# Token-stationary projection, products and loads in another order, all low halves on TensorE, another tail

### Which function is being tuned?

```python
def _layernorm(x, axis=-1, eps=1e-05):
    m = jnp.mean(x, axis=axis, keepdims=True)
    v = jnp.var(x, axis=axis, keepdims=True)
    return (x - m) / jnp.sqrt(v + eps)

# _L0_attn_ref: T = 512 tokens, D = 128, STATE = 32
xn = _layernorm(x, ln_w, ln_b)
gamma = jax.nn.sigmoid(log_gamma)
a = gamma * jnp.tanh(jnp.einsum('btd,nd->btn', xn, Wa_w) + Wa_b)
a_hat = jnp.fft.fft(a, axis=-1)
mag = jnp.maximum(jnp.abs(a_hat), 1e-08)
a_hat = a_hat * jax.nn.sigmoid(2.0 * (1.0 - mag))
u = jnp.einsum('btd,nd->btn', xn, WB_w) + WB_b
u_hat = jnp.fft.fft(u, axis=-1)
_, h_hat = jax.lax.associative_scan(combine, (a_hat, u_hat), axis=1)   # a2*a1, a2*b1 + b2
h = jnp.real(jnp.fft.ifft(h_hat, axis=-1)).astype(x.dtype)
y = jnp.einsum('btn,dn->btd', h, WC_w) + WC_b + D_skip * x

# _L0_ffn_ref: 8 experts, the best 2 of each token, I = 256
t = x * jax.lax.rsqrt(ms + EPS) * norm_scale
logits = t @ gate_w + gate_b          # top 2, softmax over them -> w
h = _swiglu(t @ w1 + b1)              # for every expert
acc = acc + w[:, e] * (h @ w2 + b2)

# reference
x = x + _layernorm(_L0_attn_ref(_layernorm(x), ...))
x = x + _layernorm(_L0_ffn_ref(_layernorm(x), ...))
```

### What does the change do?

At the front `x`'s second half is the first load of ScalarE's queue and the first constants are the second load of SyncE's; SyncE starts the weights once both halves of `x` are there. The projection keeps the turned tokens as the stationary operand and gives tokens by outputs; VectorE scales it by the token's 1/deviation, and eight products with the identity turn it into `bank`, from where ScalarE and VectorE read a and u (before: a copy, four products that spread the scales over rows, two multiplications). The columns `DCOL`, which need `third_s`, come behind the Fourier products and `mixw`. The product that forms S is split in two. The low halves of experts 6 and 7 are formed on TensorE like the others, each low half at another place. The products of H go by part first, then by tile; the second half of z1 is turned before the third expert's first half instead of after it. In the expert loop the second layers follow by the list `SECONDS`; in the tail only expert 6 and expert 7 are left, by pairs of tiles, and all sums come before the final products.

```diff
@@ -263,16 +255,18 @@
-        XT, PAU, FOLD, RB, BETA, DCOL, MIXW, ZT = (0, 1), 2, 3, 4, 6, 1, 0, 1
-        AHAT, UHAT, Y = (5, 7), 6, (4, 5, 6, 7)
-        LOW = (2, 3)
+        XT, PAU, FOLD, AU, BETA, DCOL, MIXW, ZT = (0, 1), (2, 3), 3, (4, 5), 6, 4, 0, 1
+        AHAT, UHAT, Y = (7, 1), 6, (4, 5, 6, 7)
+        LOW = (3, 2)
         Z1T, MISC, Y2 = (0, 6), 7, (6, 7)
         LAST = (0, 1, 2, 3)
         RING = (2, 3, 4, 5, 0, 1)
         SPLIT = 3
-        FORMED = 6
-        WARM = (5, 2, 4)
+        WARM = (6, 4, 5)
+
+        ROUTED = 3
+        SECONDS = {3: (0,), 4: (1, 2), 5: (3,), 6: (4,), 7: (5,)}
         PAIRS = 2
         PT = TT // PAIRS
@@ -315,7 +309,14 @@
             return bank[:, Y[j], 0:D]
         def y2_tile(e, j):
-            return bank[:, Y2[e % 2], j * D:(j + 1) * D]
+            to = Y2[e % 2] if e < NE - 2 else Y2[j // PT]
+            return bank[:, to, j * D:(j + 1) * D]
+
+        def acc_count(e, j):
+
+            if e < NE - 1:
+                return TT * e + j + 1
+            return TT * (NE - 1) + (j // PT) * 2 * PT + (PT if e == NE else 0) + j % PT + 1
         def last_tile(j):
             return bank[:, LAST[j], 0:D]
@@ -325,8 +326,10 @@
         @block.sync
         def _(sp):
+            sp.dma_start(X[:, tiles(0), :], x[pair_cols(0), :].rearrange(by_tile, p=P)).then_inc(x_in[0], 16)
+            sp.dma_start(first_s[:], first).then_inc(first_in, 16)
             for i in range(PAIRS):
-                sp.dma_start(X[:, tiles(i), :], x[pair_cols(i), :].rearrange(by_tile, p=P)).then_inc(x_in[i], 16)
+                sp.wait_ge(x_in[i], 16)
             for e in range(NE // 2):
                 sp.dma_start(w1_s[:, 2 * e:2 * e + 2, :], w1[:, 2 * e:2 * e + 2, :]).then_inc(w1_in[e], 16)
             sp.dma_start(w2_s[:], w2).then_inc(w2_in, 16)
@@ -388,7 +391,7 @@
         @block.scalar
         def _(act):
-            act.dma_start(first_s[:], first).then_inc(first_in, 16)
+            act.dma_start(X[:, tiles(1), :], x[pair_cols(1), :].rearrange(by_tile, p=P)).then_inc(x_in[1], 16)
             act.dma_start(second_s[:], second).then_inc(second_in, 16)
             act.dma_start(third_s[:], third).then_inc(third_in, 16)
@@ -410,14 +413,11 @@
             act.wait_ge(second_in, 16)
             act.wait_ge(gam_done, 1)
             act.activation(dftg[:], dft_flat, ACT.Identity, scale=gam[:, 0:1]).then_inc(dftg_done, 1)
-            act.wait_ge(proj_done, 1)
-            act.activation(au[:], bank[:, PAU, 0:2 * P].rearrange("p (k t) -> p k t", k=2),
-                           ACT.Identity).then_inc(au_done, 1)
-
-
-            act.wait_ge(scaled_done, 1)
+            act.wait_ge(turned_done, 1)
             act.wait_ge(beta_done, 1)
-            act.activation(aT[:].rearrange("p (l c) -> p c l", l=L), scaled[:, 0, :].rearrange("p (c l) -> p c l", l=L), ACT.Tanh, bias=beta[:, 0:1]).then_inc(a_done, 1)
+            act.activation(aT[:].rearrange("p (l c) -> p c l", l=L),
+                           bank[:, AU[0], 0:P].rearrange("p (c l) -> p c l", l=L), ACT.Tanh,
+                           bias=beta[:, 0:1]).then_inc(a_done, 1)
             act.activation(warm[:], two[:], ACT.Sqrt)
             for r in range(2):
@@ -453,21 +453,23 @@
             act.wait_ge(s_done, 1)
             act.activation(near[:].rearrange("p r (c l) -> p r l c", l=L), S[:, 0:2, :, :],
                            ACT.Identity).then_inc(near_done, 1)
+            w1_low(1)
             act.wait_ge(zT_ready, 1)
             act.wait_ge(dcol_done, 1)
             act.activation(skipT[:], bank[:, ZT, :], ACT.Identity, bias=dcol[:, 1:2],
                            scale=dcol[:, 0:1]).then_inc(skip_done, 1)
-            w1_low(1)
             w1_high(3)
+            w1_low(2)
+            w1_high(4)
+            w1_low(3)
+            w1_high(5)
             act.activation(warm[:], two[:], ACT.Silu)
-            w1_low(2)
-            w1_low(3)
-            w1_high(4)
-            w1_high(5)
             w1_low(4)
             w1_high(6)
+            w1_low(5)
             w1_high(7)
-            w1_low(5)
+            w1_low(6)
+            w1_low(7)
             act.wait_ge(z1T_done, 1)
@@ -558,29 +559,28 @@
                 stats(0, pair(i), lambda j: X[:, j, :])
                 dve.tensor_scalar(var[:, 0, 1, tiles(i)], mv[:, 0, tiles(i), 1], 1.0 + EPS, EPS * EPS, ALU.mult,
                                   ALU.add).then_inc(var_done[0], 1)
-                if i == 0:
-                    dve.wait_ge(beta_ready, 1)
-                    dve.tensor_tensor(beta[:], bank[:, BETA, 0:2], bab, ALU.add).then_inc(beta_done, 1)
-            for i in range(PAIRS):
+
+
+            def scale_proj(i):
                 dve.wait_ge(rs_done[0], i + 1)
+                dve.wait_ge(proj_done, i + 1)
                 for j in pair(i):
-                    dve.tensor_scalar(diag[:, j, :], ident, rs[:, 0, 1, j:j + 1], None,
-                                      ALU.mult).then_inc(diag_done, 1)
+                    dve.tensor_scalar(scaled[:, j, :, :].rearrange("p k n -> p (k n)"),
+                                      bank[:, PAU[i], j * 2 * NS:(j + 1) * 2 * NS], rs[:, 0, 1, j:j + 1], None,
+                                      ALU.mult).then_inc(scaled_done, 1)
+
+            scale_proj(0)
             dve.tensor_scalar(var[:, 0, 0, :], mv[:, 0, :, 1], EPS, None, ALU.add).then_inc(plain_done[0], 1)
             dve.tensor_scalar(nmean[:, 0, :], mv[:, 0, :, 0], -1.0, None, ALU.mult).then_inc(nmean_done, 1)
+            scale_proj(1)
+            dve.wait_ge(beta_ready, 1)
+            dve.tensor_tensor(beta[:], bank[:, BETA, 0:2], bab, ALU.add).then_inc(beta_done, 1)
             loose(dve.tensor_scalar(var[:, 1, 0, :], var[:, 0, 1, :], 1.0 + EPS, None, ALU.add))
-
-
-            dve.wait_ge(au_done, 1)
-            dve.wait_ge(rb_done, 1)
-            dve.tensor_tensor(scaled[:, 0, :], au[:, 0, :], bank[:, RB, 0:P], ALU.mult).then_inc(scaled_done, 1)
-            link(dve.tensor_tensor(scaled[:, 1, :], au[:, 1, :], bank[:, RB, 0:P], ALU.mult))
+            dve.wait_ge(turned_done, 2)
             dve.wait_ge(beta_done, 1)
             dve.tensor_scalar(uT[:].rearrange("p (l c) -> p c l", l=L),
-                              scaled[:, 1, :].rearrange("p (c l) -> p c l", l=L), beta[:, 1:2], None,
+                              bank[:, AU[1], 0:P].rearrange("p (c l) -> p c l", l=L), beta[:, 1:2], None,
                               ALU.add).then_inc(u_done, 1)
-            dve.wait_ge(dcol_ready, 1)
-            dve.tensor_copy(dcol[:], bank[:, DCOL, 0:2]).then_inc(dcol_done, 1)
             dve.wait_ge(sq_done, 2)
@@ -588,10 +588,17 @@
             for r in range(2):
                 loose(dve.tensor_copy(ahat[:, r, :], bank[:, AHAT[r], 0:P]))
             loose(dve.tensor_scalar(ahat[:, 2, :], bank[:, AHAT[1], 0:P], -1.0, None, ALU.mult))
+            dve.wait_ge(dcol_ready, 1)
+            dve.tensor_copy(dcol[:], bank[:, DCOL, 0:2]).then_inc(dcol_done, 1)
             settle()
             dve.wait_ge(gate_done, 1)
-            link(dve.tensor_tensor(S[:, 2:5, :, :].rearrange("p r l c -> p r (l c)"), ahat[:],
-                                   gate[:].rearrange("p (o m) -> p o m", o=1).to_broadcast([P, 3, P]), ALU.mult))
+            for pieces in (slice(0, 2), slice(2, L)):
+                c = slice(pieces.start * C, pieces.stop * C)
+                n = c.stop - c.start
+                loose(dve.tensor_tensor(S[:, 2:5, pieces, :].rearrange("p r l c -> p r (l c)"), ahat[:, :, c],
+                                        gate[:, c].rearrange("p (o m) -> p o m", o=1).to_broadcast([P, 3, n]),
+                                        ALU.mult))
+            settle(chain[0] - 1)
             dve.wait_ge(ucol_done, 1)
             E = K[:, :, 1:]
             for l in range(1, L):
@@ -754,7 +761,6 @@
             second_var(1)
             first_sum(1)
             second_norm(1)
-            hid_half(0, 0)
             dve.wait_ge(z1T_done, 2)
             dve.tensor_scalar(tT_hi[:, pair_cols(1)], bank[:, Z1T[1], 0:HALF], norm_scale, None,
                               ALU.mult).then_inc(thi_done[1], 1)
@@ -795,11 +801,6 @@
                                        ALU.mult))
                 dve.tensor_tensor(wts[:], oh[:, 0, :, :], oh[:, 1, :, :], ALU.add).then_inc(wts_done, 1)
-            def low_late(e):
-                dve.wait_ge(w1_round, e + 1)
-                dve.tensor_tensor(w1_lo[:, e, :], w1_s[:, e, :], w1_hi[:, e, :].bitcast(F32),
-                                  ALU.subtract).then_inc(lo_late, 1)
-
             def begin_sum():
                 dve.wait_ge(rs_plain[1], 1)
@@ -831,16 +832,12 @@
                         hid(e, pair_cols(i), evacs(whole_unit(e, 1, HB - 1)))
                 if e == 0:
                     route_weights()
-                if e == LAG - 1:
+                if e == SPLIT - 1:
                     residual()
-                    for late in range(FORMED, NE):
```

(170 more changed lines are left out.)

### What did one profiled run look like?

One profiled execution on the slowest core, in us unless ns is written; L12 is line 12 of the kernel. 1 busy time (PEld: TensorE's weight loads), 2 busy tenths in 40 slices (PEclk: granted clock), 3 DMA queues, 4 the chain that ended last, 5 costly groups with the idle time before them and its releaser, 6 DMA issues.

```text
span 83.8 us, 1287 instructions; the slowest of 8 cores (79.9 to 83.8 us)
## 1 busy us (share of the span) xinstructions
PE 64.9 (77%) x410; PEld 50.1 (60%) x410; DVE 57.9 (69%) x241; ACT 45.9 (55%) x93; POOL 12.0 (14%) x27
## 2 busy tenths in 40 slices
PE   4897029539697299799799999999999999889000
PEld 1265029424461254388599887698898989798000
DVE  1285201389998867598499999979385675959970
ACT  0844902999977306649986992391919284000510
POOL 5147110000000023311064000000000000000540
PEclk9999999999999965999999999999999999999985
DMA  0949999710000000000000000000000000000022
GB/s 20 236 112 190 309 315 375 298 60 0 4 8 0 0 0 0 0 0 4 0 0 8 4 0 0 0 0 0 0 0 0 8 0 0 0 0 0 0 63 63
DMA packets 2326, 4.35 MB, mean 52 GB/s; under 512 B 240, under 2 KB 1552, under 8 KB 2192
## 3 DMA queue, kind: packets, MB, share of 16 engines
q1 hardware_dynamic: 1744, 3.62, 14.6%
q10 hardware_dynamic: 576, 0.65, 2.9%
HBM read 4.01 MB, written 0.26 MB: 51 GB/s over the span
## 4 chain that ended last, share of the span: by engine, by line
PE 50%; DVE 22%; DMA 12%; ACT 7%; issue 4%; ACTq 1%; POOLq 1%; POOL 1%; DVEq 0%
DMA third_s<-in_third 12%; PE bank L1024 11%; PE bank L991 9%; PE bank L994 9%; PE bank L992 8%; PE bank L945 4%; DVE acc L813 3%; ACT glu L485 2%; ACT lin L486 2%; ACT L429 2%; PE bank L928 1%; PE bank L1062 1%; DVE q L629 1%; PE bank L921 1%; PE bank L962 1%
## 5 line engine op out<-in xcount | busy, mean ns | idle before, releaser
L485 ACT ACTIVATE glu<-bank,b1g 128x256 f32<-128x256 f32 (+1 forms) x22 | 12.0, 588 | 10.9 <-PE bank L994 10.9
L991 PE MATMUL bank<-tT_hi,w_hi 128*128 128x256 f32 (+1 forms) x44 | 15.3, 348 | 1.2 <-DVE tT_hi L759 0.6
L1024 PE MATMUL bank<-w_s,lin 128*128 128x128 f32 x128 | 15.3, 275 | 0.6 <-DVE acc L813 0.6
L1024 PEld LDWEIGHTS bank<-w_s,lin 128*128 128x128 f32 x128 | 15.1, 192 | 1.2 <-issue 0.7
L994 PE MATMUL bank<-tT_lo,w_hi 128*128 128x256 f32 (+1 forms) x44 | 14.8, 336 | 0.0
L992 PE MATMUL bank<-tT_hi,w_lo 128*128 128x256 f32 (+1 forms) x44 | 14.5, 330 | 0.0
L356 POOL TENSOR_TENSOR rs<-var,half 128x2 f32<-128x2 f32 (+1 forms) x9 | 6.2, 690 | 57.3 <-DVE var L857 33.2
L486 ACT ACTIVATE lin<-bank,b1l 128x256 f32<-128x256 f32 (+1 forms) x22 | 12.1, 592 | 0.0
L749 DVE SCALAR_TENSOR_TENSOR lin<-glu,lin 128x512 f32<-128x512 f32 (+1 forms) x12 | 10.4, 870 | 0.4
L991 PEld LDWEIGHTS bank<-tT_hi,w_hi 128*128 128x128 f32 x44 | 8.3, 188 | 3.2 <-issue 1.0
L813 DVE SCALAR_TENSOR_TENSOR acc<-bank,wts,acc 128x128 f32<-128x128 f32 x32 | 9.0, 343 | 1.2 <-PE bank L1024 1.2
(11 more groups left out here) (159 smaller groups left out, 92.5 us busy)
## 6 DMA issues: line engine op xcount, KB each, us to landing
w_s<-in_w SPq DMA_DIRECT2D x4, 512.0 KB, 11.4
w_s<-in_w SPq DMA_DIRECT2D x1, 1024.0 KB, 15.1
third_s<-in_third ACTq DMA_DIRECT2D x1, 348.0 KB, 10.2
X<-in_x SPq DMA_DIRECT2D x2, 128.0 KB, 3.1
second_s<-in_second ACTq DMA_DIRECT2D x1, 128.0 KB, 3.2
out<-fin SPq DMA_DIRECT2D x1, 128.0 KB, 1.9
first_s<-in_first ACTq DMA_DIRECT2D x1, 99.0 KB, 2.8
b_blocks<-in_b SPq DMA_DIRECT2D x4, 4.0 KB
```

Of the source, the lines that this page charges most:

```text
L485: return act.activation(dst, src, ACT.Silu, bias=b1g[:, e, h:h + 1], scale=ALPHA)
L991: pe.matmul(dst, w1_hi[:, e, c], tT_hi[:, t], start=True, stop=False)
L1024: last = pe.matmul(to, lin[:, e, h, tile_cols(j)], w2_s[:, e, h * D:(h + 1) * D], start=(h == 0), stop=(h == HB - 1))
```

### What were the times without the change?

| what | us |
|---|---|
| median of 3 runs | 86.09 (85.92 to 86.1) |
| time of the profiled execution | 85.62 |
| its span, slowest core | 83.8 |
| spans of the 8 cores | 79.9 to 83.8 |
| busy: PE, DVE, ACT, POOL | 64.9, 57.9, 45.9, 12.0 |
| chain that ended last, by engine | PE 50%, DVE 22%, DMA 12%, ACT 7% |

### What did the forecast say?

The front was taken as bound by third_s's transfer, landing about 12 us in. Gains of 3.1, 0.8, 0.5 and 0.2 us less 0.2 us made 4.4 us, from 86.09 to about 81.7 us, range 80.0 to 83.9 us.

### What happened to the run time?

Faster: a run takes 3.8% less time than it did.

The changed kernel took 82.53 us as a median of four executions (81.94 to 83.17), the kernel before 86.03 us. The ratio is 0.9619, with a 95% interval of 0.9557 to 0.968: 3.5 us faster. The execution whose profile is shown here was the longest of the four, 83.17 us, so differences between the two profiles come out smaller than the difference of the medians.

A forecast was written before the change was run, and what follows sets the result against it.

The forecast's parts named there:

- main step: Front: moving the wait for third_s behind the Fourier products lets the squares start earlier; 3.1 us kept for it.
- the Fourier products of a were held by the wait for third_s: Front, TensorE: columns awaiting third_s block these products; squares could start at about 10.4 us instead of 13.76 us.
- the first constants would come perhaps 0.3 us later: Front loads: constants second on their queue, perhaps 0.3 us later; tanh still ends near its old time.
- the new projection did not do as much as the old one: Projection: predicted about as much work as the old: copy and row-scale products dropped, eight turning products added.
- all that follows the gate shifts with it: Behind the squares: gate, VectorE's scan and all that follows come earlier with them; 3.1 us kept for this step.
- a deduction of 0.2 us: Whole kernel: split product, longer warming and output stores leaving closer together take back 0.2 us.
- the starving of this stage: Ahead of H's products: held-back weights starve roundings and low halves, H 2 us later, 87.0 us; slower had chance 0.06.
- the earlier turning and the low halves leaving VectorE: Second half of z1 turned one expert earlier hides TensorE's waits, low halves leave VectorE: 0.8 us.
- the tail gives 0.5 us: Tail: one expert's work goes back under TensorE's full stretch, VectorE's sums become eight in a row: 0.5 us.
- the products of H by part: Products of H: their reordering gives 0.2 us.

### Why was the prediction right, and which steps missed?

The forecast was 81.7 us by a gain of 4.4 us; the change gave 3.5 us and the kernel takes 82.53 us. The direction and the range held, the sum was too large, and its main step was paid out only in part.

The main cause of the measured outcome lies in three parts. Two lie behind the scan and arrived in full: the second half of z1 is turned one expert earlier, which, taken back together with VectorE's first clamp, made the stage from tT_hi to the first second layer 1.00 us longer and the kernel 84.15 us; and the tail has one expert's products and sums less, and the stage behind the first second layer is 0.89 us shorter (32.02 to 31.13 us). The third is the largest and arrived only in part: TensorE no longer stands at third_s, which alone, in the kernel before, gave 2.9 us (83.22 against 86.15 us). On the mean of the cores y, the result of the attention part, came 1.82 us earlier by that alone. In the changed kernel the way from the first constants to the gate became 2.92 us shorter on that mean, but y came only 0.57 us earlier: later constants, and TensorE's low halves and warming ahead of the products of H, took back the rest.

1. That the Fourier products of a were held by the wait for third_s, and that the squares could start near 10.4 us: right. With this wait alone moved in the kernel before, they started at 10.45 us on the core looked at. The size was 2.9 us instead of 3.1 us; third_s still landed near 12 us there, and VectorE, which wants its columns before the gated product, waited for them until 14.55 us, 1.3 us past the end of the gate. In the changed kernel third_s lands 5.1 to 5.8 us after its issue instead of 8.0 to 10.6 us, as the weights wait for x; putting the wait back in front then costs nothing (82.57 us).
2. That the first constants would come perhaps 0.3 us later and the tanh end near its old time: wrong. As second load of SyncE's queue they were used at 4.1 to 6.0 us instead of 3.6 to 4.2 us, 1.23 us later on the mean. The tanh started 0.57 us later (9.34 against 8.77 us), so the new projection did not do as much as the old one, as the prediction had it, but was some 0.7 us shorter, and that hid half of the miss. With the loads queued as before y came 0.73 us earlier and the kernel took 82.01 us, which is within the noise of 82.53 us.
3. That all that follows the gate shifts with it: wrong, and this is the step that failed most. The low halves had been put into gaps on TensorE that the old order had, and six of them and four warming products (before: four and two) now stood ahead of the products of H. These began 1.83 us after VectorE started H instead of 0.45 us (the lag). With low halves and warming placed as before, the lag was 0.44 us and the kernel took 81.51 us (two executions near 80.85 us and two near 82.2 us); without the four warming products alone the lag was 0.99 us and the kernel took 82.19 us. The prediction had priced longer warming only inside a deduction of 0.2 us, and had named the starving of this stage as a way to slower, but by late weights, which no run showed. How much the queue costs hangs on how fast its first products run, which no run took apart: in the changed kernel the lag was 0.81 us on the one core where all low halves ran at full speed, 1.64 to 1.66 us on five where two pairs of low-half products ran slowly (up to 2.04 us a pair instead of 1.02 to 1.13 us), and 2.78 us on two with three such pairs, so by the difference of 1.83 and 0.81 us an estimated 1.0 us of the mean goes with the slow pairs. The kernel before had slow pairs on six cores too, and a lag of 0.44 or 0.45 us on all eight, because TensorE still waited 0.62 to 2.10 us for H there.
4. That the earlier turning and the low halves leaving VectorE give 0.8 us: right in kind, larger: 1.14 us from tT_hi to the first second layer. It is the turning, with the clamp that moved with it. With the low halves of two experts back on VectorE the stage stayed at 13.81 us.
5. That the tail gives 0.5 us: mis-sized, at 0.89 us. It was not isolated by a run of its own; the stage is 32.02 us in both kernels with the old tail and 31.13 or 31.14 us in all six with the new one, whatever their loads, low halves and turning. On the slowest core the wait of 1.17 us ahead of the last sums is gone, and the statistics of the first two tiles begin right behind the eighth sum.
6. That the products of H by part give 0.2 us: the time from the first of them to y went from 0.98 to 0.76 us on the mean of the cores, so right.

In sum, on the mean of the cores in the two profiles: constants to gate -2.92, constants later +1.23, gate to y +1.12, y to tT_hi -0.18, from there to the first second layer -1.14, and to the end -0.89, together -2.78 us. The medians differ by 3.5 us; the profiled execution of the changed kernel was its longest, and where the constants land varies from one execution to the next.

### What carries over to other kernels?

A gain in front of a long stretch on one engine arrives at its end only if the other engines have their own work done by then: after finding what a wait hides, add up what the waiting engine must do, in program order, before the next point where both meet. Work that was filler in a gap becomes the limit when the gap closes; warming products that stand right before a needed product are the first to take out, if the engine has real work ahead of them. A small load that all else waits for goes first on its queue, and large loads that are not needed for long are issued behind it; here, with them held back, moving the wait was no longer needed. A gain at a wait that ends at a different time on each core is larger in the time of the slowest core (2.9 us) than on the mean of the cores (1.82 us), so compare like with like before you call a gain lost.

### What did the runs show of the hardware?

TensorE ran the same products at two speeds, and on some cores the granted clock shows it and on others it does not. Windows of the changed kernel's core 1 (us, busy of PE, PEld, DVE, ACT, POOL, granted clock, DMA share, GB/s), two rows of its chain, and the first of these windows on core 3:

```profile
16.00:18.00 2.00, 2.00 (x3) 0.96 (x4) 1.90 (x11) 1.77 (x5) 0.00 (x0) 1.00 0.51 209
...
24.00:28.00 4.00, 3.88 (x22) 1.66 (x15) 2.62 (x11) 2.40 (x3) 0.00 (x0) 1.00 0.00 0
```

```profile
20.04 0.43 PE bank L944
...
22.48 0.23 PE bank L944
```

```profile
16.00:18.00 2.00, 2.00 (x5) 1.01 (x3) 1.97 (x13) 1.59 (x5) 0.00 (x0) 0.50 0.52 209
```

The two rows of the chain are the same product, 0.43 us and 0.23 us of it on the chain. Of L943 one product takes between 590 and 1190 ns on core 1; that is up to the ratio of two between the clock's levels, 2.4 and 1.2 GHz, but the granted clock reads 1.00 in both windows. The core's first three pairs of L943 took 2.04, 1.91 and 1.37 us, behind 1.52 us without work, the later ones 1.02 to 1.13 us. Core 7 is like it: three slow pairs, a clock of 1.00 between 16 and 18 us, a lag of 2.78 us. The five cores with two slow pairs (1.64 to 1.66 us) do show the fall: 0.50 to 0.62 between 16 and 18 us, and 1.00 from 20 us on. The one core without a slow pair (0.81 us) read 0.50 from 8 to 14 us and 1.00 from 16 us on, though it too had stood idle 1.56 us before its first pair. So the level goes with the slow pairs on six cores and the column misses it on two; why the fall comes at a different time on each core stays open. The Trainium skill, "TensorE: Matmul & The Clock Gate", section "Seeing it yourself", warns that the recorded clock events have been seen to be unreliable on trn2; here the durations speak against the column on the two cores named, and they were used. In the projection, too, the same product (L905) took 421 ns as a median on six cores and 275 ns on two, whose tanh began 3.5 us after the constants instead of 4.2 to 4.8 us on the others.
